# Edge attention as one flat loop over (chunk, block) pairs, and the second layer's list of units built in the projection

### What is the reference?

```python
# layer 0: attention over edges
ft = (content @ W).reshape(N, H, D)
e = (s_src + p_src)[src] + (s_dst + p_dst)[dst]
e = jax.nn.leaky_relu(e, negative_slope=0.2)
emax = jax.ops.segment_max(e, dst, num_segments=N)
ex = jnp.exp(e - emax[dst])
denom = jax.ops.segment_sum(ex, dst, num_segments=N)
a = ex / denom[dst]
msg = ft[src] * a[:, :, None]
out = jax.ops.segment_sum(msg, dst, num_segments=N)
# layer 1: sums over the same edges
agg = jax.ops.segment_sum((x @ M)[edge_src], edge_dst, num_segments=N)
```

### What was edited?

The pairs become one flat sequence. Each engine that needs it keeps chunk and block of the current pair in registers (Pair) and steps them without a branch; the loop takes two pairs a turn, and its length is computed on VectorE ahead of the stage. Buffers are chosen by the parity of the pair: two PSUM accumulators, two sets of message buffers for the first half, two of the exponentials, a copy of the factors of the block for each parity. TensorE puts the transposes and the spreading of pair t+1 between the sums of pair t; VectorE makes the one-hots of pair t before it weighs the second half of pair t-1. The exponentials are made for each pair, not for each chunk. SyncE loads the index lists by DMA and tells when rows have come and when a buffer is free. The 438 DMAs of SyncE are gone; the list is made in the projection, by 7 VectorE operations for each 128 entries, an indirect gather and a store by GpSimd. A load of scores in an unused branch of the next stage is made conditional, some semaphores are used again rather than taken anew, and each buffer of the last stage's gathers has two semaphores in place of one.

```diff
+def lists_of(eng, c):
+    z = c.z
+    rounds = eng.value_load(c.rounds[0:1, 0:1], min_val=1, max_val=z.T * z.NE // z.SL + 1)
+    return (rounds * z.SL + 2 * z.SL + P - 1) >> 7
...
+            with pool.Fori(0, lists_of(pool, c)) as i:
+                pool.wait_ge(list_ready, after(i + 1))
+                pool.tensor_copy(list_now[:, :], list_idx[:, ds(i, 1)]).then_inc(list_held, 1)
+                pool.wait_ge(list_held, after(i + 1))
+                alone(c, pool)
+                pool.indirect_dma_start(list_rows[:, :], None, src_units,
+                                        bass.IndirectOffsetOnAxis(ap=list_now[:, 0:1], axis=0)).then_inc(list_moved, 16)
+                pool.wait_ge(list_moved, i * 32 + 16)
+                alone(c, pool)
+                pool.dma_start(src_runs[ds(i * P, P), :], list_rows[:, :]).then_inc(list_moved, 16)
+                pool.wait_ge(list_moved, i * 32 + 32)
...
+            def entries():
+                before, behind, less = (c.listed[:, n, :] for n in range(3))
+                step = Chain(dve, list_step, 6)
+                dve.tensor_copy(entry[:, :], c.node[:, 0:1]).then_inc(list_step, 1)
+                dve.wait_ge(list_step, after(1))
+                with dve.Fori(0, lists_of(dve, c)) as i:
+                    step.begin(i)
+                    step.level = after(1)
+                    step.link(dve.tensor_scalar(inside[:, :], before, entry[:, 0:1], None, ALU.is_le))
+                    step.link(dve.scalar_tensor_tensor(inside[:, :], behind, entry[:, 0:1], inside[:, :], ALU.is_gt, ALU.mult))
+                    step.link(dve.tensor_tensor(inside[:, :], inside[:, :], less, ALU.mult))
+                    step.link(dve.tensor_reduce(shift[:, :], inside[:, :], AX.X, ALU.add))
+                    step.link(dve.tensor_tensor(shift[:, :], shift[:, :], entry[:, :], ALU.add))
+                    dve.tensor_scalar(list_idx[:, ds(i, 1)], shift[:, :], float(z.NE - 1), None, ALU.min).then_inc(list_ready, 1)
+                    step.link(dve.tensor_scalar(entry[:, :], entry[:, :], float(P), None, ALU.add))
+                    step.end()
...
+                if g == 2:
+                    entries()
...
+            ch.link(dve.tensor_copy(span_f[:, :, :], c.spans[0:1, 0:2 * z.NB].rearrange("o (s c) -> o s c", c=2)))
+            ch.link(dve.tensor_tensor(many[:, :], span_f[:, :, 1], span_f[:, :, 0], ALU.subtract))
+            ch.link(dve.tensor_reduce(total[:, :], many[:, :], AX.X, ALU.add))
+            ch.link(dve.tensor_scalar(c.couples[:, :], total[:, :], -1.0, None, ALU.add))
+            ch.link(dve.tensor_scalar(c.couples[:, :], c.couples[:, :], 1, None, ALU.arith_shift_right))
...
+class Pair:
+    def __init__(self, eng, c):
+        self.eng, self.c = eng, c
+        name = lambda n: eng.alloc_register(f"{c.phase}_{n}")
+        self.sc, self.b, self.hi, self.last = name("chunk"), name("block"), name("block_end"), name("last")
+        lo, hi = load_span(eng, c, 0)
+        eng.reg_mov(self.sc, 0)
+        eng.reg_mov(self.b, lo)
+        eng.reg_mov(self.hi, hi)
+    def chunk(self):
+        return self.eng.snap(self.sc, min_val=0, max_val=self.c.z.NB + 1)
+    def block(self):
+        return self.eng.snap(self.b, min_val=0, max_val=self.c.z.T - 1)
+    def step(self):
+        eng, shift = self.eng, self.c.z.T.bit_length()
+        lo, hi = load_span(eng, self.c, self.chunk() + 1)
+        eng.reg_mov(self.last, ((eng.snap(self.b) + ((1 << shift) + 1) - eng.snap(self.hi)) >> shift) & 1)
+        last = eng.snap(self.last)
+        eng.reg_mov(self.b, (eng.snap(self.b) + 1) * (1 - last) + lo * last)
+        eng.reg_mov(self.hi, eng.snap(self.hi) * (1 - last) + hi * last)
+        eng.reg_add(self.sc, self.sc, self.last)
...
-            r = sp.alloc_register(f"{c.phase}_entries")
-            sp.reg_mov(r, 0)
-
-            def list_block(b):
-                lo, hi = load_run(sp, c, b)
-                with sp.Fori(lo, hi) as e:
-                    sp.dma_start(src_runs[ds(sp.snap(r, min_val=0, max_val=T * z.NE - 1), 1), :],
-                                 src_units[ds(e, 1), :]).then_inc(run_st, 16)
-                    sp.reg_add(r, r, 1)
-
-            NQ = (T - 1) // 4
-            with sp.Fori(0, NQ) as it:
-                for j in range(4):
-                    list_block(NQ * (j + 1) - it)
-            list_block(0)
-            sp.dma_start(src_runs[ds(sp.snap(r, min_val=0, max_val=T * z.NE), 2 * z.SL), :],
-                         src_units[0:2 * z.SL, :]).then_inc(run_st, 16)
-            sp.wait_ge(run_st, after((sp.snap(r) + 1) * 16))
-            alone(c, sp)
+            with unless_wide(c, sp):
...
+                def load(sc, u):
+                    sp.dma_start(idx[u][:, :], c.src_all[:, ds(sc * K, K)]).then_inc(idx_in[u], 16)
...
+                with sp.Fori(0, z.NB // NR) as i:
+                    for u in range(NR):
+                        sc = NR * i + u
+                        sp.wait_ge(gathered[u], (i + 1) * 16 * K)
+                        alone(c, sp)
+                        sp.sem_inc(rows_in, 1)
+                        load(sc + NR, u)
+                        sp.wait_ge(msg_ready, after(sp.snap(r) * 2))
+                        alone(c, sp)
+                        sp.wait_ge(last_msg_ready, after(sp.snap(r) * 2))
+                        sp.sem_inc(rows_free, 1)
...
+                    for u in range(NR):
+                        pool.wait_ge(idx_in[u], after((i + 1) * 16))
+                        alone(c, pool)
+                        pool.wait_ge(rows_free, after(NR * i + u + 1))
+                        alone(c, pool)
+                        for k in range(K):
+                            pool.indirect_dma_start(rows[:, u, k, :], None, tab,
+                                                    bass.IndirectOffsetOnAxis(ap=idx[u][:, k:k + 1], axis=0)
+                                                    ).then_inc(gathered[u], 16)
...
+                def scores(p, u):
+                    act.wait_ge(rows_in, after(at.chunk() + 1))
+                    act.activation(fb[p][:, :, :, :], c.factors[:, ds(at.block(), 1), :, :], ACT.Copy)
+                    act.activation(ab[p][:, :, :, 0, :], rows[:, ds(u, 1), :, D:], ACT.Exp, bias=c.less_top[:, 0:1])
+                    act.activation(ab[p][:, :, :, 1, :], rows[:, ds(u, 1), :, D:], ACT.Exp, bias=c.less_top[:, 1:2],
+                                   scale=NEG_SLOPE).then_inc(ab_ready, 1)
+                def multiply(t, p, h, u):
+                    act.wait_ge(w_ready, after(8 * t + 4 * h + 3))
+                    for n in range(H):
+                        last = act.activation(msg[p][h][:, KV:KV + 1, n, 0:HD], rows[:, ds(u, 1), h * HK + KV, n * HD:(n + 1) * HD],
+                                              ACT.Copy, scale=msg[p][h][:, KV, n, HD:])
+                    last.then_inc(last_msg_ready, 1)
...
+                with act.Fori(0, less + 1) as i:
+                    for p in range(2):
+                        t = 2 * i + p
+                        for h in range(2):
+                            act.wait_ge(turned, after(2 * t + h + 1))
+                            act.activation(oht[h][:, :], tp[h][:, :], ACT.Copy).then_inc(oht_ready, 1)
+                        act.reg_mov(old, buf)
+                        u = act.snap(old, min_val=0, max_val=NR - 1)
+                        multiply(t, p, 0, u)
+                        at.step()
+                        scores(1 - p, hold())
+                        multiply(t, p, 1, u)
...
+                def main(t, p, ahead):
+                    pe.wait_ge(acc_added, after(t + 1))
+                    for k in range(HK):
+                        last = add(t, p, 0, k)
+                    last.then_inc(main_done, 1)
+                    if ahead:
+                        turn(t + 1, 1 - p)
+                    for k in range(HK // 2):
+                        add(t, p, 1, k)
+                    if ahead:
+                        spread_factors(t + 1, 1 - p)
+                    for k in range(HK // 2, HK):
+                        last = add(t, p, 1, k)
+                    last.then_inc(main_done, 1)
+                turn(0, 0)
...
+                def take(t, p):
+                    dve.wait_ge(acc_added, after(t))
+                    a_b = c.acc[:, ds(dve.snap(done[1], min_val=0, max_val=T - 1), 1), :].rearrange("p a d -> p (a d)")
+                    dve.tensor_tensor(a_b, a_b, accp[p][:, 0:H * A], ALU.add).then_inc(acc_added, 1)
...
+                def move(p):
+                    dve.reg_mov(buf, at.chunk() & (NR - 1))
+                    dve.reg_mov(done[1], done[0])
+                    dve.reg_mov(done[0], at.b)
+                    at.step()
+                    offsets(p)
+                def one(t, p):
+                    match(t, p)
+                    weigh_rows(t - 1, 1 - p, 1)
+                    take(t, p)
+                    move(1 - p)
```

(183 more changed lines are left out.)

141 lines of the change are left out of this document (65 added, 76 removed).

### What did one profiled run look like?

One profiled execution on the slowest core, in us unless ns is written; L12 is line 12 of the kernel. 1 busy time (PEld: TensorE's weight loads), 2 busy tenths in 40 slices (PEclk: granted clock), 3 DMA queues, 4 the chain that ended last, 5 costly groups with the idle time before them and its releaser, 6 DMA issues. The chain is left out here.

```text
span 5432.5 us, 85868 instructions
## 1 busy us (share of the span) xinstructions
PE 4018.5 (74%) x17950; PEld 2681.9 (49%) x17951; DVE 2290.8 (42%) x5853; ACT 1625.0 (30%) x4163; POOL 3436.6 (63%) x3577
## 2 busy tenths in 40 slices
PE   5566676677776677732999448989998988796877
PEld 3355555555555555532666424555555544453534
DVE  5555556655566655664222512323332322222211
ACT  2234444444444444443332501212121211120112
POOL 0577777776666665525222077777777777777774
PEclk8778888888888977855999768999999998897989
DMA  3344443333333333313222665555555555555553
GB/s 96 96 108 108 108 108 106 107 106 97 92 94 93 94 88 84 79 27 128 83 91 83 221 202 157 162 160 158 162 158 159 159 161 160 156 162 158 158 159 109
DMA packets 372947, 678.48 MB, mean 125 GB/s; under 512 B 158034, under 2 KB 225729, under 8 KB 372763
## 3 DMA queue, kind: packets, MB, share of 16 engines
q0 software_dynamic: 201152, 594.94, 39.3%
q1 hardware_dynamic: 136098, 50.25, 3.8%
q10 hardware_dynamic: 35641, 32.63, 1.9%
HBM read 616.23 MB, written 62.24 MB: 125 GB/s over the span
## 5 line engine op out<-in xcount | busy, mean ns | idle before, releaser
L1855 POOL DMA_INDIRECT sums_and_experts_rows<-rows_sums,sums_and_experts_idx x1760 | 1720.6, 978 | 591.7 <-issue 563.3
L590 POOL DMA_INDIRECT attend_bounded_rows<-rows_attention,attend_bounded_idx x1568 | 1484.4, 947 | 806.5 <-issue 635.7
L810 PE MATMUL attend_bounded_accp<-attend_bounded_msg,attend_bounded_oh 128*128 128x260 f32 x3904 | 1232.0, 484 | 347.7 <-DVE attend_bounded_msg L872 347.7
L810 PEld LDWEIGHTS attend_bounded_accp<-attend_bounded_msg,attend_bounded_oh 128*128 128x128 f32 x3904 | 943.6, 248 | 560.6 <-issue 364.7
L1904 PE MATMUL sums_and_experts_accp<-sums_and_experts_rows,sums_and_experts_oh 128*128 x1752 | 688.5, 430 | 395.5 <-SPq L1871 345.0
L2043 ACT ACTIVATE sums_and_experts_hid<-sums_and_experts_up,all_aff 128x512 f32<-128x512 f32 (+1 forms) x416 | 311.2, 752 | 1054.5 <-PE sums_and_experts_up L1945 561.1
L769 ACT ACTIVATE attend_bounded_msg<-attend_bounded_rows,attend_bounded_msg 128x64 f32<-128x64 f32 x1952 | 519.3, 337 | 288.8 <-DVE attend_bounded_msg L869 283.1
L1905 PE MATMUL sums_and_experts_accp<-sums_and_experts_rows,sums_and_experts_oh 128*128 x1752 | 531.3, 303 | 0.0
L1904 PEld LDWEIGHTS sums_and_experts_accp<-sums_and_experts_rows,sums_and_experts_oh 128*128 x1752 | 185.5, 106 | 699.3 <-issue 569.8
L872 DVE TENSOR_TENSOR attend_bounded_msg<-attend_bounded_rows,attend_bounded_weight 128x768 f32<-128x768 f32 x488 | 465.4, 954 | 16.8
L764 ACT ACTIVATE attend_bounded_oht<-attend_bounded_tp 128x512 bf16<-128x512 bf16 x488 | 279.6, 594 | 637.8 <-PE attend_bounded_tp L792 634.7
(11 more groups left out here) (261 smaller groups left out, 3958.1 us busy)
## 6 DMA issues: line engine op xcount, KB each, us to landing
sums_and_experts_rows<-rows_sums,sums_and_experts_idx POOLq DMA_INDIRECT x1760
attend_bounded_rows<-rows_attention,attend_bounded_idx POOLq DMA_INDIRECT x1568
experts_gelu_rows<-slot_rows SPq DMA_DIRECT2D x28, 516.0 KB, 3.8
collect_y<-results POOLq DMA_DIRECT2D x14, 896.0 KB, 7.4
rows_sums<-collect_thirds SPq DMA_DIRECT2D x7, 1344.0 KB, 5.2
src_runs<-src_units SPq DMA_DIRECT2D x438, 2.0 KB
sums_and_experts_own<-turned_rows ACTq DMA_DIRECT2D x53, 128.0 KB, 2.5
rows_attention<-project_rows SPq DMA_DIRECT2D x7, 910.0 KB, 4.4
```

Source lines behind the costliest of these rows:

```text
L590: pool.indirect_dma_start(rows[u][:, k, :], None, tab, bass.IndirectOffsetOnAxis(ap=idx[u][:, k:k + 1], axis=0)).then_inc(gathered[u][k * ...
L810: last = pe.matmul(accp[:, 0:H * A], oh[u % 2][h][:, k, :], msg[h][:, k, :, :].rearrange("p h a -> p (h a)"), start=(h == 0 and k == 0), s ...
L1855: pool.indirect_dma_start(rows[k][:, u, :], None, tab, bass.IndirectOffsetOnAxis(ap=idx[:, u, k:k + 1], axis=0)).then_inc(gathered[u], 16)
```

### How long did it take before?

| group, of the page | count | busy us | mean ns |
|---|---|---|---|
| L590 POOL gathers of the attention | 1568 | 1484.4 | 947 |
| L810 PE sums of messages | 3904 | 1232.0 | 484 |
| L792 PE transposes | 1952 | 185.5 | 222 |
| L764 ACT copies of the transposes | 488 | 279.6 | 594 |
| L769 ACT messages, last column | 1952 | 519.3 | 337 |
| L852 DVE one-hot | 488 | 318.8 | 687 |
| L872 DVE messages | 488 | 465.4 | 954 |

### What was expected?

Attention was taken as bound by gathers at 10.0 us a chunk, then by VectorE's pairs at 7.5 us. The sum was 5407 - 150 + 5 = 5262 us, 8 times in 10 between 5220 and 5345.

### What happened to the run time?

Faster: a run takes 2.3% less time than it did.

The changed kernel takes 5292.22 us (median of 4 runs, 5289.09 to 5295.05) against 5413.08 (4 runs, 5405.2 to 5421.78): a ratio of 0.9774, 95% interval 0.9758 to 0.9791, 121 us less. The profiled execution took 5289.09 us, its span is 5287.4 us and its mean clock 0.879.

What follows compares the result with a forecast made beforehand.

Steps and rivals of the forecast that it cites:

- a floor of 10.0 us: Attention gathers: 1.25 us each without stalls, so a chunk of 8 takes 10.0 us; all gathers together take 1960 us.
- 2000 us: Attention stage after the change: 131 chunks at the gathers' floor (1310 us), then 92 pairs (690 us), 150 us less.
- the same working: Attention stage: chunks at 10.0 us until pairs bind, from 1.33 a chunk on, then the remaining pairs at 7.5 us.
- VectorE's own work: Attention pairs: once the chain no longer closes within a pair, VectorE's work is the limit, about 7.5 us a pair.
- register work that nothing hides: VectorE in each attention pair: stepping registers costs half of the 2.4 us it idled ahead of the next chunk's offsets.
- gaps: VectorE in each attention pair: small gaps add 0.6 us to 5.6 us of operations and half of 2.4 us idle.
- the list on VectorE: Projection: making the list adds some 8 us to VectorE.
- a load made conditional: The load made conditional gives back about 3 us.
- GpSimd's part of the list: Projection: GpSimd's part in making the list is hidden and adds no time.
- The last stage: Last stage: bound by its own gathers, it keeps its time.

### Why was the prediction right?

**The main cause.** For most of its length the attention stage was bound by a chain within each pair of a chunk and a block, 8.57 us long: one-hots on VectorE, their transposes on TensorE, the weighing, and the sums, before the next pair could follow. The change lets TensorE turn the one-hots and spread the factors of the next pair between the sums of this one, and the pair falls to 7.3 us where it binds. With only this interleaving undone, and all new buffers kept, the kernel took 5442.27 us and its pairs 8.57 us again, against 5292.22 us with it: 150 us, more than the whole gain of 121. The rest of the change costs as it stands: with the list alone moved to the projection the kernel took 5416.05 us against 5409.9, of which the interval leaves 0 to 15, and the flat loop with all its buffers, but not interleaved, took 26 us more than that. Whether the interleaving would gain as much without the second set of buffers is not shown.

**Where the gain ends.** The prediction said that a chunk of eight gathers at 1.25 us each sets a floor of 10.0 us, that pairs bind only where a chunk has more of them than fit, and that the stage would fall from 2152 to 2000 us. It fell to 2000.7. GpSimd issued 240 gathers in each 300 us up to 1800 us, the pairs 36, 40 and 41 as chunks came to have more. With one gather of eight left out the stage was 135 us shorter in the changed kernel, and 66 in the one before (29 against a run of the same loop at a higher clock), where the pairs kept their 35 to 36 in 300 us: the limit moved from the pairs to the gathers. What binds within a gather is argued and not tested: GpSimd waits for nothing that the profile shows between two gathers (0.30 us) while the DMA engines are busy for a share of 0.40, which speaks for the issuing and not the moving of bytes; leaving gathers out takes away both. The Trainium skill, "Perfetto Trace Analysis", section "Optimizing DMA Performance", says that the slices on an issuing engine's track are descriptor generation and not data movement, and counts a track solid with them as a way of being DMA-bound. The trace agrees, with slices of 946 ns that fill 227 of 300 us at a DMA share of 0.40.

**The hit on 2000 us is in part luck.** The pair was forecast at 7.5 us and took 7.3, by which the same working gives some 1977 us (145 chunks at 10.0, then 72 pairs at 7.3). Against that, the sum had no term for the 15.6 us from the first gather (194.7 us) to the first weighed rows (210.3). The two misses nearly cancel.

**VectorE's pair.** VectorE's own work was forecast as the new limit of a pair, and it was: from 1800 to 2100 us it waited for no other engine. The sum had 5.6 us of operations, 1.2 of register work that nothing hides and 0.6 of gaps, which make 7.4 and were put at about 7.5. The pair measured 7.3, but by other terms. In those 300 us, for 41 pairs, VectorE was busy 202.67 us, 4.9 a pair and not 5.6, since an operation's record begins before the one ahead of it has ended. It idled 80.6 us ahead of the offsets, where the registers are stepped, 1.97 a pair and not 1.2. Some 0.4 us a pair of other gaps is left, not 0.6. The register work was the term most under-sized: over the stage VectorE idles 480 us for it in 244 pairs, as long as the 464 us that it idled between chunks before. The Trainium skill, "Perfetto Trace Analysis", section "DVE / Act Engine Instruction (TENSOR_ADD, Activation, etc)", says that the sequencer pushes an instruction into a wait queue and is then ready for the next. The trace of the kernel before agrees, where 48 of the 244 pairs, those of a chunk's later blocks, began their offsets with no idle ahead of them. In the changed kernel all 244 had some 2.0 us bare, and why the queue did not cover it there stays open.

**The baseline was mis-sized.** The forecast took 145 us off and the measured gain is 121. The forecast of 5262 us stood on a median of 5407, where the kernel before then measured 5413, so the time came out 30 us over it, inside the range. The 2152 us of the stage came from a profiled execution of 5434 us, 21 us over the median of 5413; the profiled execution of the changed kernel, 5289, was 3 us under its own. Between the two profiles the difference is therefore 145 us, and between the medians 121. The old loop with the list alone moved ran its stage in 2115.6 us at a clock of 0.90, against 2152.2 at 0.84, so the old stage varies by some 37 us, and the median run presumably has a shorter one than the profile that was read.

**The front was mis-sized.** 8 us were forecast for the list on VectorE, less 3 for a load made conditional. The first gather came 15.6 us later. VectorE's list work took 9.4 us of that, from 102.2 us to the next operation at 111.6. Another 3.1 stand ahead of it, where the preparation has more to do for the list (the projection's first statistics begin at 72.0 us and not 68.9). Some 2.4 came behind it: with the list moved but the index lists still copied by ScalarE the first gather was only 13.2 us later. GpSimd's part of the list was hidden, as forecast: GpSimd had been idle for 57 us before its first gather. Behind the stage, the time from the last messages to the first statistics fell by 5.5 us (3.6 with the old loop), where the conditional load is the likely cause and 3 was forecast. The last stage kept its time within 4.3 us, as forecast.

### What carries over to other kernels?

Where an engine that works in program order serves two steps of a chain, put the next item's early step between the parts of this item's late one: here taking that away alone cost 150 us, and the buffers for two items without it, with the registers that serve them, cost 26 us. Before sizing such a gain, find the floor that comes next, by count and spacing of the issues on the engine behind the chain, and work out stretch by stretch which of the two binds. Stepping a loop by registers is a term of the sum: it cost VectorE 1.97 us in each of 244 pairs. Take a stage's length and a kernel's time from the same execution; here the profile lay 21 us above the median.

### What did the runs show of the hardware?

The old loop's time tends to go with the granted clock: with the list alone moved, 10 runs spread over 35 us, from 5396.79 us at a mean clock of 0.877 to 5432.06 at 0.860 (13 runs of the kernel before spread over 16 us). Its pairs were 36 in 300 us at 0.90 and 34.7 at 0.81. The changed kernel spread over 6 us in 4 runs, but so few do not show that standing on the gathers makes it steadier: the kernel without the interleaving, bound by its pairs, spread over 4.7 us in 4 runs. An indirect gather of 128 rows took 946 ns and came every 1.25 us whether SyncE issued its 438 small DMAs beside it (179.5 to 719.5 us of the kernel before, 241 gathers from 300 to 600 us) or none (240 in 300 us of the changed kernel).
